# Another order of feed-forward, attention and projections in the steps of an encoder

**Trace summary.** How to read it: one execution, slowest core, us unless ns; L and a number is a source line. 1 busy time by engine, 2 the same in 40 slices (tenths; PEclk the granted TensorE clock), 3 DMA queues, 4 the chain that set the end, 5 groups by cost and what they waited for, 6 DMA issues and landing times. The chain is left out here.

```text
span 2742.4 us, 30918 instructions
## 1 busy us (share of the span) xinstructions
PE 2188.2 (80%) x10340; PEld 1410.9 (51%) x10340; DVE 1553.6 (57%) x2609; ACT 918.0 (33%) x1568; POOL 753.3 (27%) x598
## 2 busy tenths in 40 slices
PE   6845745667463999998768999999999999997396
PEld 5722212222122566666645767667676767665275
DVE  3759789697885211111134667666676767665332
ACT  3033332333320311110005465554646455552010
POOL 0015253152532000000013344343535344342101
PEclk9977868778685999998687999999999999998598
DMA  5000000000002477774111011100111011100494
GB/s 163 1 26 0 0 0 0 0 0 0 0 0 72 126 221 219 217 218 128 37 36 35 1 36 36 36 26 10 36 35 36 1 36 36 36 1 1 133 256 144
DMA packets 56922, 164.00 MB, mean 60 GB/s; under 512 B 13430, under 2 KB 30058, under 8 KB 56074
## 3 DMA queue, kind: packets, MB, share of 16 engines
q1 hardware_dynamic: 56042, 160.97, 20.6%
q0 software_dynamic: 768, 1.57, 0.2%
HBM read 153.27 MB, written 9.24 MB: 59 GB/s over the span
## 5 line engine op out<-in xcount | busy, mean ns | idle before, releaser
L629 PE MATMUL mam_y<-s_mam_hc,s_kept_ident 128*128 128x512 f32 x384 | 252.6, 813 | 185.0 <-DVE s_mam_hc L734 185.0
L726 DVE TENSOR_TENSOR_SCAN s_mam_state<-s_mam_da,s_mam_dbu 128x1536 f32<-128x1536 f32 x64 | 328.5, 5138 | 34.2 <-POOL s_mam_dbu L480 29.1
L480 POOL TENSOR_TENSOR s_mam_dbu<-s_mam_dtu,s_mam_b 128x1536 f32<-128x1536 f32 x64 | 240.0, 3757 | 354.6 <-ACT s_mam_b L552 277.4
L1579 PE MATMUL enc_g<-s_enc_h1T,s_enc_w 96*128 96x512 f32 x576 | 259.9, 602 | 1.0 <-ACT s_enc_h1T L1408 1.0
L629 PEld LDWEIGHTS mam_y<-s_mam_hc,s_kept_ident 128*128 128x128 f32 x384 | 92.9, 257 | 319.0 <-DVE s_mam_hc L734 218.4
L1363 POOL TENSOR_TENSOR s_enc_var<-s_enc_var,s_enc_neg_half 128x2 f32<-128x2 f32 x96 | 67.4, 703 | 633.9 <-DVE s_enc_var L1698 633.9
L1589 PE MATMUL enc_g<-s_enc_w,s_enc_gT 128*128 128x192 f32 x1152 | 203.0, 330 | 15.9 <-ACT s_enc_gT L1450 15.9
L1589 PEld LDWEIGHTS enc_g<-s_enc_w,s_enc_gT 128*128 128x128 f32 x1152 | 185.6, 190 | 19.2 <-issue 19.2
L1515 PE MATMUL enc_g<-s_enc_hT,s_enc_w_qkv 96*96 96x512 f32 x384 | 173.5, 606 | 16.6 <-ACT s_enc_hT L1408 13.6
L1579 PEld LDWEIGHTS enc_g<-s_enc_h1T,s_enc_w 96*128 96x128 f32 x576 | 107.9, 192 | 125.2 <-issue 125.2
L1358 POOL TENSOR_SCALAR s_enc_kbd<-s_enc_kT,s_kept_head_rows 96x512 f32<-96x512 f32 x96 | 166.0, 1742 | 12.3 <-ACT s_enc_kT L1416 12.3
(11 more groups left out here) (309 smaller groups left out, 3897.3 us busy)
## 6 DMA issues: line engine op xcount, KB each, us to landing
s_ffn_w<-ffn_w SPq DMA_DIRECT2D x128, 576.0 KB, 3.9
s_enc_w<-enc_w SPq DMA_DIRECT2D x24, 576.0 KB, 8.5
s_moe_wi<-moe_wi SPq DMA_DIRECT2D x23, 576.0 KB, 5.8
s_moe_wo<-moe_wo SPq DMA_DIRECT2D x23, 576.0 KB, 6.0
s_tok_x<-x_grid SPq DMA_DIRECT2D x6, 1296.0 KB, 12.1
s_enc_rows<-enc_rows SPq DMA_DIRECT2D x12, 576.0 KB, 6.6
s_enc_w_qkv<-enc_w_qkv SPq DMA_DIRECT2D x12, 432.0 KB, 3.5
ffn_y_scratch<-s_ffn_y SPq DMA_DIRECT2D x64, 48.0 KB, 3.4
```

What stands on the lines that cost most here:

```text
L480: nc.gpsimd.tensor_tensor(dbu[j][:, :, :], dtu[:, :, :], b_sb[j][:, :].unsqueeze(1).broadcast_to([P, CI, HTOK]), ALU.mult).then_inc(dbu_re ...
L629: mm = nc.tensor.matmul(y_bank[c][:, :], kept.ident[:, :], hc[j][:, c, :], start=first, stop=last)
L726: nc.vector.tensor_tensor_scan(state[j][:, :, :].rearrange("p c t -> p (c t)"), da[j][:, :, :].rearrange("p c t -> p (c t)"), dbu[j][:, :, ...
L1579: mm = nc.tensor.matmul(ring.bank(use)[:, :], w_1[f // 2 % 2][:, j, m * P:(m + 1) * P], h1T[:, j, :], start=(j == 0), stop=(j == 1))
```

**Starting point.**

- median time: 2746.8 us
- the profiled execution's own time: 2744.14 us
- its span: 2742.4 us
- TensorE busy: 80% of the span
- VectorE / ScalarE / GpSimd busy: 57% / 33% / 27%
- one steady encoder step: 44.0 us
- TensorE busy in such a step: 42.15 us
- VectorE, ScalarE busy in such a step: about 29.7, 24.3 us
- granted TensorE clock in these steps: 1.00

**Reference program.**

```python
def layer(h, p):
    r = h
    q = (h @ wq + bq_).reshape(b_, l_, H, HD)      # H = 12 heads, HD = 16
    k = (h @ wk + bk_).reshape(b_, l_, H, HD)
    v = (h @ wv + bv_).reshape(b_, l_, H, HD)
    w = jax.nn.softmax(SCALE * jnp.einsum('blhd,bmhd->bhlm', q, k), axis=-1)
    o = jnp.einsum('bhlm,bmhd->blhd', w, v).reshape(b_, l_, d_)
    h = r + (o @ wo + bo_)
    h = _ln(h, g1, be1)
    ff = jax.nn.gelu(h @ w1 + bf1, approximate=False) @ w2 + bf2
    h = _ln(h + ff, g2, be2)
    return (h, None)
```

**Change tried.** TensorE now computes all six feed-forward inputs ahead of the scores, two feed-forward outputs ahead of the first attended product, the turned norm ahead of the second turned attention, and the four output projections last. ScalarE does all six gelus ahead of the four exponents and its second attended copy behind the gains of the turned norm; the explicit load of the exponent's table is gone. VectorE takes each statistic of the feed-forward output one place earlier among the attended tiles.

```diff
-            plan += [("ot", k, 0), ("o", k, 0), ("o", k, 1), ("ot", k, 1)] if mine else []
+            plan += [("ot", k, 0)] if mine else []
             plan += [("t2", f + 2, m) for m in range(2) if p and f + 2 < NJ]
-            plan += [("o", k, 2), ("o", k, 3)] if mine else []
+            plan += [("ot", k, 1)] + [("o", k, t) for t in range(HT)] if mine else []
...
                 if k < NJ:
-                    nc.scalar.preload_act_table(ACT.Exp)
                     keys(k)
...
                 if f >= 0:
-                    for m in range(FC // 2):
+                    for m in range(FC):
                         gelu(f, m)
                 if k < NJ:
                     for t in range(HT):
                         exponent(k, t)
-                if f >= 0:
-                    for m in range(FC // 2, FC):
-                        gelu(f, m)
-                if k < NJ:
                     attended(k, 0)
-                    attended(k, 1)
                 if f >= 0 and f + 2 < NJ:
                     weights_in(act, f + 2)
                     for m in range(2):
                         gain(("t2", f + 2, m), hT[:, f % 2, :, :], c_n[(f + 2) // 2 % 2], hT_ready)
+                if k < NJ:
+                    attended(k, 1)
...
                 if not first:
-                    for m in range(FC // 2):
+                    for m in range(FC):
                         ffn_in(f, m)
                 if not last:
                     for t in range(HT):
                         scores(k, t)
                 if not first:
-                    for m in range(FC // 2, FC):
-                        ffn_in(f, m)
-                for t in range(HT - 1):
-                    if not last:
-                        pv(k, t)
-                    if not first:
-                        ffn_out(f, t)
+                    ffn_out(f, 0)
+                    ffn_out(f, 1)
+                if not last:
+                    pv(k, 0)
                 if not first:
-                    ffn_out(f, HT - 1)
+                    ffn_out(f, 2)
                 if not last:
+                    pv(k, 1)
+                if not first:
+                    ffn_out(f, 3)
+                if not last:
+                    pv(k, 2)
                     turn_o(k, 0)
-                    pv(k, HT - 1)
-                    out_proj(k, 0)
-                    out_proj(k, 1)
-                    turn_o(k, 1)
+                    pv(k, 3)
                 if not first and f + 2 < NJ:
                     turn_norm("t2", f + 2, f, n2_ready, HT * f)
                 if not last:
-                    out_proj(k, 2)
-                    out_proj(k, 3)
+                    turn_o(k, 1)
+                    for t in range(HT):
+                        out_proj(k, t)
...
                     inverse(k, 1)
+                if f >= 0:
+                    stats(f, 0, False)
+                if k < NJ:
                     attended(k, 0)
                     inverse(k, 2)
                 if f >= 0:
-                    stats(f, 0, False)
+                    stats(f, 1, False)
                 if k < NJ:
                     attended(k, 1)
                     inverse(k, 3)
                 if f >= 0:
-                    stats(f, 1, False)
+                    stats(f, 2, False)
+                    normed(f, 0, False)
+                    normed(f, 1, False)
                 if k < NJ:
                     attended(k, 2)
                 if f >= 0:
-                    stats(f, 2, False)
-                    normed(f, 0, False)
-                    normed(f, 1, False)
                     stats(f, 3, False)
```

**Effect.** The edit cost 0.92% of the run time.

The changed kernel takes 2771.9 us (median of 4 runs, 2771.34 to 2773.42) against 2746.9 us before (4 runs): 25.0 us more, a ratio of 1.0092 with a 95% interval of 1.0075 to 1.011. It is slower.

The account below looks back on a forecast made before the run. TensorE was taken to set the encoder's pace. Losing 1.2 us in each of 22 steps, 26 us, less about 2 us given back by two end steps, against 2746.9 us before, gave 2770 us, range 2735 to 2788.

Parts of the forecast that it names:

- the later start of VectorE's chain: VectorE's attention chain: first maximum moves from 1895.9 to about 1901.2, yet the last norms end near 1920.3 again.
- the two halves of the step: Encoder step, cut at the last second norm: norm ends about 40.9 us in, then 4.3 us to the next step.
- the two waits: End of a step: TensorE waits about 2 us for the norms; ScalarE's second attended copy adds about 0.4 us.
- About 2 us: TensorE's wait ahead of the turned norm, for VectorE's last two norms: about 2 us.
- about 0.4 us: ScalarE's second attended copy, behind two gains of 0.83 us and needed by projections 2 and 3: adds about 0.4 us.
- 1.2 us lost a step: Encoder step: the next one starts near 1924.6 instead of 1923.4, in 22 steps, 26 us.
- all four projections (2.7 us): Behind the turned norm: four projections (2.7 us) and the turned attention (0.45 us), where only the second projection pair stood.
- the ends of the encoder: Two end steps of the encoder, said to give back about 2 us.
- no term for the clock: TensorE's granted clock in the encoder's steady steps: taken as full, so no time was added for it.

**Why the prediction was right.**

It said 2770 us (2735 to 2788), slower; measured were 2771.9 us against 2746.9 us before. Its mechanism was the right one: TensorE waits for the second norms, and more work than before stands behind them. Two of its steps failed, and several sizes were off. Of the 22 steps that have a turned norm beside attention, a quiet one below is one of the many that agree to 0.02 us.

- **The main cause.** The new tail of a step puts the second turned attention and ScalarE's second attended copy behind the turned norm and its two gains, and all of that behind VectorE's last second norm. The next step can't begin before projections 2 and 3, and these need that copy. From the end of that norm to the next step it is 4.61 us instead of 3.01 us. The loss is 1.58 us a step: the changed kernel with the old tail put back and nothing else has quiet steps of 43.36 us instead of 44.94 us and takes 2734.9 instead of 2771.9 us. How the loss divides between the transposes and the copy is open; TensorE's wait for the copy is 0.69 us of it.
- **What the rest of the change gives.** The run of all feed-forward inputs and gelus ahead of the scores gives back 0.66 us a step (44.02 to 43.36 us with the old tail): the 13.1 us of waiting for the gelu in 20 steps are gone, and the last norm ends 40.3 us into the step instead of 41.0 us. Net 0.92 us a step, which over 22 steps is 20.2 us.
- **No part of the loss: the later start of VectorE's chain.** The prediction began with this chain of maxima, transposes and norms starting 5.3 us later, and had it end where it did before. It had its length nearly right, 19.1 us forecast and 18.7 us measured, from the first maximum at 1913.83 to the last norm at 1932.50. So the later start costs nothing: with the scores left in their old place and the new tail alone a step lost 1.55 us just the same (44.02 to 45.57 us, 2783.5 us in all).
- **Sizes: the two halves of the step.** The prediction had the last norm end about 40.9 us into the step and 4.3 us from there to the next; measured were 40.3 and 4.61 us. So it missed most of what the change gives and made the tail's loss too small.
- **Sizes: the two waits.** "About 2 us" ahead of the turned norm was 1.42 us after its first two transposes; "about 0.4 us" for ScalarE was 0.69 us. So "1.2 us lost a step" was 0.92 us in a quiet one.
- **Only half of the tail matters.** The prediction counted all four projections (2.7 us) as put behind the norm. With projections 0 and 1 moved ahead of the turned norm the quiet step stayed at 44.95 us. They were never on the chain; the turned attention and the copy are.
- **Step that failed: the ends of the encoder.** It expected 2 us back from two end steps. None came: the first step took 1.2 us longer, and the stretch from step 23 to the end 1.3 us. In the first step the exponent's table load, with the early one removed, stands right ahead of the first exponent (1464.59 to 1465.87 us), and TensorE's wait for the first transposed probabilities is 2.87 us; it is 1.87 us before the change, and also in the kernel with the new tail that kept the early load. That does not settle the step, which lasts 37.54 us with the early load and the new tail and 37.30 us with the old tail and no early load, against 37.07 us before; the clock is at half for most of it in all of them, and how the 1.2 us divides stays open. Step 23 has the new tail too: its second turned attention waits 1.42 us, its four projections take 4.45 us, with a granted clock of 0.66 over the 5 us around them, and its last projection ends 44.8 us into it instead of 43.8 us. With the old tail put back it ends at 43.1 us.
- **Step that failed: no term for the clock.** Before, the granted clock was 1.00 in the steady steps. After, it was 0.68 and 0.63 in the last 4.1 us of two of four steps that last 45.70 us instead of 44.94 us. The four together last 3.0 us more than quiet ones; in sum the 22 steps stand 4.0 us above 22 quiet ones, against 1.4 us before. The errors, a step sized too dear and a clock and ends sized too cheap, nearly cancel; that the forecast lies within 2 us of the measured time is in part luck.

The change also takes away two of four table loads a step, 1.28 us each. One of the two stood right ahead of the three gelus for which TensorE waited 0.65 us in a step (1903.03 to 1904.31 us, the gelus until 1906.17 us); the other, at the start of a steady step, held nothing up. The loads and the gelus' earlier place went in one edit, so no run says which of them freed those 0.65 us. The Trainium skill, ScalarE: Activation LUTs, section "Table sets: the hidden batching unit", advises to batch calls by table set. The timelines agree that this saves loads: with all gelus ahead of all exponents a step has two instead of four.

**What to carry to other kernels.**

When an order is changed, follow each engine's list up to the thing that opens the next round, and look which two items in the same in-order list stand in the wrong order for it. Here a 0.83 us copy behind two gains of 0.83 us on ScalarE, an engine 49% busy (22.0 of 44.9 us), cost TensorE 1.58 us a step together with the transposes that feed it. Filling an idle gap of the busiest engine was worth nothing while the chain that ends the round stayed as it was: with two projections moved into a gap of 1.42 us the step stayed at 44.95 us, and the gap came back behind them.

A change of several parts can hide a gain: this one held 0.66 us a step that one edited tail set free.

**What the runs showed of the hardware.**

In the kernels with a wait of TensorE over 1 us near the end of a step, some steps last longer than the wait makes them, at a lower granted clock. The windows of the changed kernel over the end of two quiet steps between two long ones; the columns are the stretch, its length, the busy times of TensorE, its weight loads, VectorE, ScalarE and GpSimd, the granted clock of TensorE, then DMA:

```profile
1707.50:1711.60 4.10, 4.10 (x20) 4.07 (x19) 1.79 (x6) 1.64 (x4) 0.00 (x0) 0.68 0.00 0
1752.50:1756.60 4.10, 3.41 (x24) 3.14 (x23) 2.32 (x9) 2.33 (x4) 0.38 (x1) 1.00 0.00 0
...
1842.40:1846.40 4.00, 3.31 (x23) 3.04 (x22) 2.27 (x8) 2.32 (x4) 0.29 (x1) 1.00 0.00 0
1888.00:1892.10 4.10, 4.10 (x18) 4.10 (x17) 1.84 (x7) 1.67 (x4) 0.00 (x0) 0.63 0.00 0
```

A value between 0.5 and 1 is a mix of the two levels, 1.2 and 2.4 GHz. The same four projections take 2.97 us where the turned norm waits for nothing, and 4.18 us after the 1.42 us gap in a long step:

```profile
1888.15 4.18 PE L1566 MATMUL enc_g<-s_enc_w_o,s_enc_oT 96*128 96x192 f32 x16
```

In the kernel with projections 0 and 1 moved, the gap of 1.99 us stands just ahead of projection 2, and the clock falls in the products that open the next step. Windows over those in a quiet and a long step:

```profile
1766.30:1773.50 7.20, 7.20 (x21) 2.90 (x20) 6.18 (x13) 3.34 (x6) 4.53 (x5) 1.00 0.00 0
1811.30:1818.50 7.20, 7.20 (x15) 2.62 (x14) 6.19 (x12) 2.42 (x4) 4.58 (x5) 0.76 0.00 0
```

The sixteen products take 8.73 us there instead of 7.03 us, which is the whole 1.70 us of a long step:

```profile
1811.32 8.73 PE L1511 MATMUL enc_g<-s_enc_hT,s_enc_w_qkv 96*96 96x512 f32 x16
```

The long steps come at regular distances, every third there, every fourth or fifth in the changed kernel. The seven of that kernel last 12 us more than quiet steps, the four of the changed one 3.0 us. The kernel with early scores and the new tail, with gaps of 1.14 and 0.69 us, has three of 46.31 us, 0.75 us each. Where the turned norm waits for nothing all 22 steps are equal (949.1 us), and from the third step of the encoder on the clock is 1.00 in every one of the 22 in the kernel before and with the old tail put back, whose longest waits in a quiet step are 0.65 and 0.62 us. This is one profile of each.

The Trainium skill, TensorE: Matmul & The Clock Gate, section "What's actually happening", tells of these two levels and that TensorE's own activity decides between them. The rows agree: in these steps the clock falls only in the kernels with a gap over 1 us, and in more steps with one gap of 1.99 us (seven) than with two of 1.42 and 0.69 us (four). Why a given step loses it and its neighbours with the same gaps don't, no run here settles.
